# Three ReLU outputs of a graph network kept in PSUM, and one low half moved from GpSimd to VectorE

### What does this kernel compute?

```python
# x (64,128,256), adj (64,128,128), all float32
h = relu(layernorm(x))
o1 = relu(adj @ (h  @ W1) + b1)
o2 = relu(adj @ (o1 @ W2) + b2)
x = x + adj @ (o2 @ W3) + b3
h2 = relu(layernorm(x))
q, k = split(h2 @ Wqk); v = h2 @ Wv
w = (q * (adj @ (k * mask))).sum(-1) * mask / sqrt(256)
out = x + softmax(w)[:, :, None] * v
```

### What does the change do?

`o1` of pairs 1 and 3 and `o2` of pair 0 take one form: ScalarE writes the high half to SBUF and then the whole back into the same PSUM bank, and VectorE subtracts the high half from the whole there. For o1 that replaces the SBUF tile as target and source. For o2 of pair 0 ScalarE runs four activations instead of two, VectorE runs the subtraction in the place of the copy of the high half, and GpSimd's subtraction is gone. A product that takes one of these banks later now waits for the low half. In the orders `o2_hi:0` becomes `o2_lo:0` on VectorE, and `o2_lo:0` leaves GpSimd's; no other step moves (the lists are otherwise only written on one line).

```diff
-HIGH_FROM_PSUM = {"o1": (1, 3), "o2": ()}
+WHOLE_IN_PSUM = {"o1": (1, 3), "o2": (0,)}
 DVE_ORDER:
-... zT_lo:3 aT_hi:1 o2_hi:0 o1_lo:3 s3_lo:0 zT_lo:2 o2_hi:1 ...
+... zT_lo:3 aT_hi:1 o2_lo:0 o1_lo:3 s3_lo:0 zT_lo:2 o2_hi:1 ...
 POOL_ORDER:
-... w_lo:w3 aT_lo:0 add_b3:1 o2_lo:0 aT_lo:1 add_b3:0 qk_lo:0 ...
+... w_lo:w3 aT_lo:0 add_b3:1 aT_lo:1 add_b3:0 qk_lo:0 ...
+        def whole(product, p):
+            return by_chunk(product, p) if p in WHOLE_IN_PSUM[product] else feat[p]
...
             def o1_whole(p):
...
-                if p in HIGH_FROM_PSUM["o1"]:
+                if p in WHOLE_IN_PSUM["o1"]:
                     for c in range(C):
                         nc.scalar.activation(feat_hi[p][:, c], by_chunk("o1", p)[:, c], ACT.Relu, bias=b1_col[:, c:c + 1]).then_inc(o1_hi_made[p], 1)
                 for c in range(C):
-                    nc.scalar.activation(feat[p][:, c], by_chunk("o1", p)[:, c], ACT.Relu, bias=b1_col[:, c:c + 1]).then_inc(o1_made, 1)
+                    nc.scalar.activation(whole("o1", p)[:, c], by_chunk("o1", p)[:, c], ACT.Relu, bias=b1_col[:, c:c + 1]).then_inc(o1_made, 1)
...
             def o2_whole(p):    # the same edit, with "o2"
...
             def o1_low(p):
                 dve.wait_ge(o1_made, C * on_act["o1", p])
                 dve.wait_ge(o1_hi_made[p], C)
-                nc.vector.tensor_tensor(feat_lo[p][:], feat[p][:], feat_hi[p][:].bitcast(F32), ALU.subtract).then_inc(o1_lo_made, 1)
+                nc.vector.tensor_tensor(feat_lo[p][:], whole("o1", p)[:], feat_hi[p][:].bitcast(F32), ALU.subtract).then_inc(o1_lo_made, 1)
+
+            def o2_low(p):
+                dve.wait_ge(o2_made, C * on_act["o2", p])
+                nc.vector.tensor_tensor(feat_lo[p][:], whole("o2", p)[:], feat_hi[p][:].bitcast(F32), ALU.subtract).then_inc(o2_lo_made[p], 1)
...
 # a bank is free when (in `read`):
-  "o1": lambda p: (o1_made, C * on_act["o1", p])
+  "o1": lambda p: (o1_lo_made, on_dve["o1_lo", p]) if p in WHOLE_IN_PSUM["o1"] else (o1_made, C * on_act["o1", p])
-  "o2": lambda p: (o2_made, C * on_act["o2", p])
+  "o2": lambda p: (o2_lo_made[p], 1) if p in WHOLE_IN_PSUM["o2"] else (o2_made, C * on_act["o2", p])
...
             def product_s3(p):
...
-                pe.wait_ge(o2_lo_made, on_pool["o2_lo", p])
+                pe.wait_ge(o2_lo_made[p], 1)
```

More of the change, by code:

```diff
@@ L56 @@
 DVE_ORDER = """
[L57 to L62, removed]
+stats1:0 aggr1:0 minus_mean:0 stats1:1 aggr1:1 scale_aT:0 center:1 scale_aT:1 w_hi:w1 w_lo:w1 zT_lo:0 w_hi:w2 zT_lo:1 stats1:2 o1_hi:0 o1_lo:0 stats1:3 aggr1:3 aggr1:2 o1_lo:1 shift1:3 aT_hi:0 w_hi:w3 w_hi:wv shift1:2 zT_lo:3 aT_hi:1 o2_lo:0 o1_lo:3 s3_lo:0 zT_lo:2 o2_hi:1 x1:0 stats2:0 aT_hi:3 aggr2:0 o1_hi:2 o2_hi:3 o1_lo:2 s3_lo:1 shift2:0 x1:1 stats2:1 aggr2:1 aT_hi:2 h2m_lo:0 s3_lo:3 shift2:1 o2_hi:2 x1:3 stats2:3 aggr2:3 h2m_lo:1 h2T_lo:0 shift2:3 s3_lo:2 m_lo:0 x1:2 stats2:2 aggr2:2 h2T_lo:1 shift2:2 h2T_lo:3 weigh:1 h2m_lo:3 h2m_lo:2 h2T_lo:2 weigh:0 weigh:3 weigh:2 least:0 p_row:0 out:3 out:4 out:2 out:5 out:6 out:7
 """
 POOL_ORDER = """
-pow1:0 pow1:1 w_lo:w2 pow1:3 pow1:2 w_lo:w3 aT_lo:0 add_b3:1 o2_lo:0 aT_lo:1 add_b3:0 qk_lo:0 minus_mask:0 o2_lo:1
-pow2:0 o2_lo:3 aT_lo:3 add_b3:3 pow2:1 qk_lo:1 o2_lo:2 pow2:3 aT_lo:2 add_b3:2 w_lo:wv pow2:2 add_v:0
+pow1:0 pow1:1 w_lo:w2 pow1:3 pow1:2 w_lo:w3 aT_lo:0 add_b3:1 aT_lo:1 add_b3:0 qk_lo:0 minus_mask:0 o2_lo:1 pow2:0 o2_lo:3 aT_lo:3 add_b3:3 pow2:1 qk_lo:1 o2_lo:2 pow2:3 aT_lo:2 add_b3:2 w_lo:wv pow2:2 add_v:0
 """
@@ L212, in gnn_kernel @@
         s2_done, s2_made = sem("s2_done"), sem("s2_made")
-        o2_done, o2_made, o2_hi_made, o2_lo_made = sem("o2_done"), sem("o2_made"), sems("o2_hi_made", range(PAIRS)), sem("o2_lo_made")
+        o2_done, o2_made, o2_hi_made, o2_lo_made = sem("o2_done"), sem("o2_made"), sems("o2_hi_made", range(PAIRS)), sems("o2_lo_made", range(PAIRS))
         s3_done, s3_hi_made, s3_lo_made = sem("s3_done"), sem("s3_hi_made"), sem("s3_lo_made")
@@ L318, in o2_low @@
                 pool.wait_ge(o2_hi_made[p], C)
-                pool.tensor_tensor(feat_lo[p][:], feat[p][:], feat_hi[p][:].bitcast(F32), ALU.subtract).then_inc(o2_lo_made, 1)
+                pool.tensor_tensor(feat_lo[p][:], feat[p][:], feat_hi[p][:].bitcast(F32), ALU.subtract).then_inc(o2_lo_made[p], 1)
             def add_v(p):
@@ L373, in o2_whole @@
                 act.wait_ge(o2_done, on_pe["o2", p])
-                if p in HIGH_FROM_PSUM["o2"]:
+                if p in WHOLE_IN_PSUM["o2"]:
                     for c in range(C):
@@ L377, in o2_whole @@
                 for c in range(C):
-                    nc.scalar.activation(feat[p][:, c], by_chunk("o2", p)[:, c], ACT.Relu, bias=b2_col[:, c:c + 1]).then_inc(o2_made, 1)
+                    nc.scalar.activation(whole("o2", p)[:, c], by_chunk("o2", p)[:, c], ACT.Relu, bias=b2_col[:, c:c + 1]).then_inc(o2_made, 1)
             def s3_high(p):
@@ L577, in _ @@
                     "scale_aT": scale_aT, "aT_hi": aT_high, "o1_lo": o1_low,
-                    "zT_lo": zT_low, "o1_hi": o1_high, "o2_hi": o2_high, "s3_lo": s3_low, "x1": residual, "h2m_lo": h2m_low,
+                    "zT_lo": zT_low, "o1_hi": o1_high, "o2_hi": o2_high, "o2_lo": o2_low, "s3_lo": s3_low, "x1": residual, "h2m_lo": h2m_low,
                     "h2T_lo": h2T_low, "weigh": weigh, "least": least, "p_row": p_rows, "out": output}
@@ L584, in _ @@
         def _(pe):
-            read = {"m": lambda p: (weight_lo_made["m"], 1), "zT": lambda p: (zT_lo_made, on_dve["zT_lo", p]), "o1": lambda p: (o1_made, C * on_act["o1", p]),
-                    "s2": lambda p: (s2_made, on_act["s2", p]), "o2": lambda p: (o2_made, C * on_act["o2", p]), "s3": lambda p: (s3_lo_made, on_dve["s3_lo", p]),
+            read = {"m": lambda p: (weight_lo_made["m"], 1), "zT": lambda p: (zT_lo_made, on_dve["zT_lo", p]), "o1": lambda p: (o1_lo_made, on_dve["o1_lo", p]) if p in WHOLE_IN_PSUM["o1"] else (o1_made, C * on_act["o1", p]),
+                    "s2": lambda p: (s2_made, on_act["s2", p]), "o2": lambda p: (o2_lo_made[p], 1) if p in WHOLE_IN_PSUM["o2"] else (o2_made, C * on_act["o2", p]), "s3": lambda p: (s3_lo_made, on_dve["s3_lo", p]),
                     "x1": lambda p: (x1_made, on_dve["x1", p]), "h2T": lambda p: (h2T_lo_made, on_dve["h2T_lo", p]), "t": lambda p: (w_col_made, on_dve["weigh", p]),
```

### Where does the old version spend its time?

One profiled execution on the slowest core, in us unless ns is written; L12 is line 12 of the kernel. 1 busy time (PEld: TensorE's weight loads), 2 busy tenths in 40 slices (PEclk: granted clock), 3 DMA queues, 4 the chain that ended last, 5 costly groups with the idle time before them and its releaser, 6 DMA issues.

```text
span 56.8 us, 1154 instructions; the slowest of 8 cores (55.7 to 56.8 us)
## 1 busy us (share of the span) xinstructions
PE 51.6 (91%) x395; PEld 47.3 (83%) x395; DVE 41.4 (73%) x130; ACT 33.9 (60%) x71; POOL 29.7 (52%) x34
## 2 busy tenths in 40 slices
PE   1999499999999999999999999999999999999800
PEld 0342487999899999999999999999999999989600
DVE  2028959999573904996985999999989999348620
ACT  4403344369297996927849979979979670234000
POOL 4003700622999689898999696699540000005300
PEclk9999999999999999999999999999999999999996
DMA  0589799995000000000000000000000000000892
GB/s 0 205 241 148 279 277 323 309 309 219 6 0 12 6 0 0 0 0 0 0 0 0 17 0 0 0 0 0 0 0 0 0 0 0 12 0 0 317 359 64
DMA packets 3029, 4.40 MB, mean 77 GB/s; under 512 B 336, under 2 KB 1488, under 8 KB 3024
## 3 DMA queue, kind: packets, MB, share of 16 engines
q1 hardware_dynamic: 3024, 4.33, 24.6%
HBM read 3.28 MB, written 1.05 MB: 76 GB/s over the span
## 4 chain that ended last, share of the span: by engine, by line
PE 79%; DMA 10%; SPq 3%; DVE 2%; issue 1%; DVEq 0%
PE psum L608 66%; DMA w_raw<-in_w 10%; PE psum L697 6%; PE psum L648 3%; PE psum L731 3%; SPq L232 1%; DVE x_pair L571 1%; DVE w_hi L435 1%; SPq L238 1%; SPq L235 1%; PE psum L775 0%; PE psum L769 0%; DVEq L570 0%
## 5 line engine op out<-in xcount | busy, mean ns | idle before, releaser
L299 POOL TENSOR_TENSOR rstd<-mv,minus_half 128x2 f32<-128x2 f32 x8 | 7.2, 901 | 8.0 <-DVE mv L460 8.0
L451 DVE BATCH_NORM_STATS2 stats<-x_pair 128x6 f32<-128x256 f32 x16 | 6.0, 417 | 2.8 <-DMA x_pair<-in_x 2.6
L337 ACT ACTIVATE h<-x_pair,shift,rstd 128x256 f32<-128x256 f32 x12 | 6.6, 596 | 1.8 <-DVE shift L467 1.8
L324 POOL TENSOR_TENSOR x_pair<-x_pair,agg 128x512 f32<-128x512 f32 x1 | 1.3, 1292 | 9.8 <-ACT agg L415 9.8
L319 POOL TENSOR_TENSOR feat_lo<-feat,feat_hi 128x512 fp32r<-128x512 f32 x4 | 5.4, 1353 | 1.1 <-DVE feat_hi L517 1.1
L620 PE MATMUL psum<-zeros 128*128 128x512 bf16 x12 | 4.4, 540 | 1.2 <-DVE zeros L427 1.2
L608 PE MATMUL psum<-w_hi,feat_lo 128*128 128x256 f32 x32 | 5.4, 292 | 0.0
L608 PE MATMUL psum<-w_hi,feat_hi 128*128 128x256 f32 x32 | 5.3, 288 | 0.0
L309 POOL TENSOR_TENSOR x_pair<-x_pair,b_all 128x512 f32<-128x512 f32 x4 | 5.2, 1295 | 0.0
L608 PE MATMUL psum<-w_lo,feat_hi 128*128 128x256 f32 x32 | 5.1, 282 | 0.0
L366 ACT ACTIVATE feat<-psum,first 128x256 f32<-128x256 f32 x8 | 3.4, 476 | 2.9 <-PE psum L608 2.9
(11 more groups left out here) (98 smaller groups left out, 150.4 us busy)
## 6 DMA issues: line engine op xcount, KB each, us to landing
x_pair<-in_x SPq DMA_DIRECT2D x4, 256.0 KB, 4.6
w_raw<-in_w SPq DMA_DIRECT2D x3, 256.0 KB, 5.8
qk<-in_qkT SPq DMA_DIRECT2D x2, 256.0 KB, 7.1
out<-x_pair SPq DMA_DIRECT2D x4, 128.0 KB, 2.2
out<-x_pair SPq DMA_DIRECT2D x2, 256.0 KB, 2.5
aT<-in_adjT SPq DMA_DIRECT2D x3, 128.0 KB, 6.0
wv_raw<-in_wv SPq DMA_DIRECT2D x1, 256.0 KB, 6.7
first<-in_first SPq DMA_DIRECT2D x1, 134.0 KB, 3.9
```

The lines of the kernel that those rows point to most:

```text
L299: pool.tensor_tensor(rstd[p][:], mv[p][:, :, 1], minus_half[:], ALU.pow).then_inc(rstd_made[layer], 1)
L337: nc.scalar.activation(dst[p][:, g], x_pair[p][:, g], ACT.Relu, bias=shift[p][:, g:g + 1], scale=rstd[p][:, g:g + 1]).then_inc(made, 1)
L451: last = nc.vector.bn_stats(stats[p][:, g, 0:6], x_pair[p][:, g, :])
```

### How long did it take before?

| | |
|---|---|
| median of 3 runs | 58.65 us (58.61 to 59.37) |
| profiled execution, its own time | 58.55 us |
| its span on the slowest core (core 3) | 56.8 us (cores 55.7 to 56.8) |
| granted TensorE clock | 0.99 on core 3, 1.00 on the others |
| busy: TensorE matmul, VectorE, ScalarE, GpSimd | 91%, 73%, 60%, 52% |
| the chain that ended last | TensorE 79%, DMA 10%, SyncE's queue 3%, VectorE 2% |

### What was expected?

The prediction took TensorE's stream, 91% busy, to set the end. A wait of +0.55 us less 0.17 us given back made about +0.4 us, so 58.65 + 0.4 = 59.0 us, range 58.6 to 59.5 us.

### What happened to the run time?

Change in run time: +0.69%.

The changed kernel takes 59.3 us (median of 20 runs), the one before 58.8 us (20 runs). The ratio is 1.0069, with a 95% interval of 1.0047 to 1.0090: slower by 0.4 us (0.28 to 0.53). The profiled execution took 59.28 us, its span on the slowest core is 57.4 us; before these were 58.55 and 56.8.

The account below looks back on a forecast made before the run.

Parts of the forecast that it names:

- TensorE's stream sets the end: Whole kernel: TensorE, 91% busy and 79% of the chain that ended last, moves the end; nothing later takes the loss back.
- A pair of activations advances ScalarE by 0.71 us: ScalarE, o2 of the first pair: two activations become four, so h of the third pair ends near 20.3, not 19.61.
- TensorE loses 0.55 us: TensorE at zT, around 19.5 us: the second graph's four weight loads wait for h until about 20.4, losing about 0.55 us.
- 0.17 us come back at s3's last loads: TensorE at s3's last four loads: VectorE makes o2's low half earlier than GpSimd did, so about 0.17 us of wait goes.
- The target in PSUM costs and brings nothing.: o1 of the second and fourth pair: still four activations; only the whole's target moves to PSUM, priced at nothing.
- GpSimd's freed 1.28 us end nothing.: The low half of o2 leaves GpSimd: its freed 1.28 us and VectorE's extra 0.3 us end nothing.
- The strong way to slower: PSUM activations run longer or hold banks; three pairs each pass some 0.3 us to TensorE: 59.9 us; over 2% slower, chance 0.06.
- The time, 59.0 us.: Whole kernel: 58.65 us plus about 0.4 us gives 59.0 us, expected within 58.6 to 59.5; chance within 2% 0.92.

### Why the prediction came out, and which of its steps missed

The main cause: ScalarE makes o2 of the first pair in four activations instead of two and only then h of the third pair, so the product zT of the third pair starts 0.59 us late on TensorE, whose only other wait there was 0.23 us for a low half. Those 0.23 us come back, because s3 of the first pair no longer waits for a low half from GpSimd. That stretch is 0.35 us longer in the traces, and the time rose by 0.4 us (ratio 1.0069, 1.0047 to 1.0090). With h moved ahead of o2 on ScalarE and all else kept, the time falls from 59.3 to 58.71 us. With the two extra activations but no whole value in PSUM it stays at 59.2 us.

The sum isn't closed. Some four us earlier another 0.16 us comes back in the trace of the changed kernel (below, at the target in PSUM), so the traces add up to +0.19 us, under the measured interval of 0.28 to 0.53; the mean span of a core rose by 0.28 us. Where the rest arises stays open.

Point by point:

- *TensorE's stream sets the end, so a wait put into it stays.* It held for this wait. Behind the changed stretch the 31.24 us to the last products are the same before and after, on the median of eight cores. With h moved ahead of o2 they were 0.16 us longer, because s3 of the second pair then waited for GpSimd, so a gain put into the stream doesn't all stay.
- *A pair of activations advances ScalarE by 0.71 us, and h is later by that much.* It held: after, the two pairs start at 17.97 and 18.68 and h at 19.40, two steps of 0.71 and 0.72 us.
- *TensorE loses 0.55 us, waiting for h's second activation.* The size was near, 0.59 us, but the place was wrong. The wait stands ahead of the first of zT's eight loads, at 20.14, which is 0.74 us after h began (19.40). Once they run, they take the usual 0.88 us until s3, so the second activation is never waited for. The forecast spoke of the second graph's four loads alone; the traces show the whole wait ahead of the first graph's.
- *0.17 us come back at s3's last loads, because VectorE makes the low half.* The wait went; it was 0.23 us on the median core, 0.17 being core 3's alone. The reason given was only one of two. With the low half left on GpSimd and only o1's wholes moved to PSUM, the same 0.23 us went as well, and that kernel took 58.48 us (ratio 0.9945, 0.9907 to 0.9982). With only the low half moved to VectorE it went too (58.95 us, ratio 1.0007, 0.9973 to 1.0041). Either half of the change removes this one wait, so it counts once, and this term came out although the o1 part's share in it had been left out. That is luck.
- *The target in PSUM costs and brings nothing.* This step failed. It costs nothing on ScalarE, but VectorE's subtraction then reads one of its sources outside SBUF and no longer holds up GpSimd, which at that time makes `rstd` of the next layer norms by a power; VectorE's next step needs it, and so does ScalarE's h. In the three kernels that subtract o1 of the second pair from SBUF, VectorE's next step follows the start of GpSimd's power by 1.20 to 1.25 us on all 24 cores; in the three that subtract from PSUM by 0.72 to 0.73 us on all 24. With the o1 part alone the kernel is 0.3 us faster (0.1 to 0.5). Its traces show 0.39 us: the 0.23 at s3, and 0.16 ahead of o1 of the fourth pair, which follows the start of the powers by 3.88 to 3.91 us on the 24 cores with the source in PSUM and by 4.01 to 4.06 us on the other 24, mostly because zT of the fourth pair waits for h. The changed kernel's trace has the 0.16 us too, and the forecast's sum had no such term.
- *GpSimd's freed 1.28 us end nothing.* In the changed kernel it held: on core 3 GpSimd sat idle for 3.15 us instead of 0.26 ahead of the low half of qk, waiting for ScalarE.
- *The strong way to slower, activations to PSUM that run longer or banks held against later products,* didn't come about: the loss is the same with every whole value in SBUF (59.2 us), and the 31.24 us behind the changed stretch are the same in both.
- *The time, 59.0 us.* The change in time was near, +0.4 us. The level was 0.3 us low, about half of it because the forecast started from 58.65 us, where over twenty runs the kernel before took 58.8.

Alone, the o1 part is worth -0.3 us and the o2 part, with its whole value in SBUF, +0.4; together they are +0.4 and not +0.1. For 0.23 us the reason is that both remove the same wait, and the o2 part's +0.4 already has it taken off. The o1 part's other 0.16 us should still show. The times don't tell (59.3 us with the whole values in PSUM, 59.2 with them in SBUF, each known to some 0.1 to 0.2 us); the mean span of a core is 0.09 us shorter with them in PSUM. That the give-back of the o1 part comes from the contention with GpSimd is read from the traces and not shown by a run that takes the contention away in another way.

### What carries over to other kernels?

Before an engine with spare time gets more work, look at what stands behind that work in its order: ScalarE was busy for 60% of the span, and 0.7 us of new work ahead of one tile that TensorE wanted next made TensorE wait 0.6 us. Then try the order: one place later the same work put no wait there, and the kernel took 58.71 instead of 59.3 us. And when a change has two parts that remove the same wait, time them apart; here one part alone was the faster kernel (58.48 us) and the other carried the loss.

### What did the runs show of the hardware?

A subtraction on VectorE with both sources in SBUF and an instruction of GpSimd hold each other up. On core 3 before, VectorE's subtraction (0.69 us) started at 13.88 and GpSimd's two powers at 13.90, and they took 2.50 us (2.12 to 2.50 over the cores, median 2.15); in the changed kernel, with one source in PSUM, they took 1.63 us on that core (1.96 on core 0, 1.63 or 1.64 on the rest). The other way round, in the kernel with only the low half moved to VectorE, a subtraction from SBUF that otherwise takes 0.69 us started during an addition of GpSimd, took 1.61 us and ended 0.55 us after it. The Trainium skill says the same on its page "SBUF — State Buffer", section "Who interferes with whom": an instruction of VectorE with two SBUF inputs contends with one of GpSimd that reads SBUF, one with at most one SBUF input (outside modes that use both ports) doesn't, and the shared ports are an exclusive lock. By that rule the source in PSUM is the cure, and the traces agree: 0.72 against 1.25 us from the start of the power to VectorE's next step.

A cast on VectorE from SBUF to SBUF is held up by GpSimd too. The cast of `aT` (128x256; the other three of core 3 before took 0.25 to 0.28 us) that started during GpSimd's addition ended 0.14 to 0.16 us behind the end of that addition on all 48 cores of the six kernels, and took 0.54 to 1.20 us according to how much of the addition was left.

ScalarE's activations to PSUM are hardly shorter than those to SBUF, 461 against 472 ns in the median on core 0, and a pair advances the engine by 0.71 to 0.72 us either way. The answer for this line of the changed kernel, with durations in ns as least, median and most:

```profile
L376 ACT ACTIVATE feat<-psum,first x6: 465/472/477, 23.7 to 34.1; 128x256 f32<-128x256 f32 x6
L376 ACT ACTIVATE psum<-psum,first x2: 457/461/465, 19.1 to 19.5; 128x256 f32<-128x256 f32 x2
```

The Trainium skill's page "ScalarE: Activation LUTs", section "Step-by-step: what each stage is for", calls PSUM the target of lower latency for an activation. These rows agree by 11 ns, which no step of this kernel feels.
